# The second layer's first query unit is started inside the ternary layer, with its queries in another PSUM bank

## The edit

The queries of unit 0 of the second layer go into the second bank of `psD`, which ternary unit 7's second hidden half leaves free after its GELU, and no longer wait for the last ternary transposes to be copied. Their place in TensorE's list moves up by an output transpose, product 6 and the transposes of unit 7. The six groups of maxima, before in a row in slot (1, 0), are put two at a time between the last ternary steps, in the lists of TensorE and VectorE. Product 7 and the queries of unit 1 keep their work; on TensorE product 7 now stands after four of the six groups and ahead of the queries of unit 1, where it stood after the whole slot. In VectorE's list the low part of the queries of unit 0 moves ahead of ternary residual 6, and ternary residual 7 ahead of the last two maxima and the low part of the queries of unit 1. ScalarE splits off the high part of the queries before the last two output copies and the copies of the last transposes; its slot (1, 0) is unchanged. VectorE's reduction is only moved into a function of its own.

```diff
--- before.py
+++ after.py
@@ -272,6 +272,9 @@
 
         def parts(u):
             return [xTs[:, u, i, :, :] for i in (0, 1)]
+
+        def psq(l, u):
+            return psD2[:, 1, :] if (l, u) == (1, 0) else psQ
 
         block = es.enter_context(nc.Block())
 
@@ -711,7 +714,7 @@
                     i = a_(q[0][:, u % 2, :, :].rearrange("p c r -> p (c r)"), psQ[:, :], ACT.Copy, scale=SW)
                 else:
                     for c in range(DK):
-                        i = a_(q[0][:, u % 2, c, :], psQ[:, c * UR:(c + 1) * UR], ACT.Identity, bias=bqs[:, c:c + 1])
+                        i = a_(q[0][:, u % 2, c, :], psq(l, u)[:, c * UR:(c + 1) * UR], ACT.Identity, bias=bqs[:, c:c + 1])
                 i.then_inc(a["qhi"], 1)
 
             def outputs_hi(l, u):
@@ -961,12 +964,12 @@
             ternary_transposed(6, 1)
             ternary_rounded(7, 0)
             ternary_rounded(7, 1)
+            queries_hi(1, 0)
             ternary_out(3)
             ternary_transposed(7, 0)
             ternary_transposed(7, 1)
             ternary_out(4)
 
-            queries_hi(1, 0)
             attn_slot(1, 0)
             ternary_out(NU - 3)
             attn_slot(1, 1)
@@ -1209,7 +1212,7 @@
                                                q[0][:, u % 2, :, :].rearrange("p c r -> p (c r)"), ALU.mult, ALU.subtract)
                 for c in range(DK):
                     if l == 1:
-                        i = v.scalar_tensor_tensor(q[1][:, u % 2, c, :], psQ[:, c * UR:(c + 1) * UR], bqs[:, c:c + 1],
+                        i = v.scalar_tensor_tensor(q[1][:, u % 2, c, :], psq(l, u)[:, c * UR:(c + 1) * UR], bqs[:, c:c + 1],
                                                    q[0][:, u % 2, c, :], ALU.add, ALU.subtract)
                 i.then_inc(a["qlo"], 1)
 
@@ -1223,21 +1226,26 @@
                 v.tensor_tensor(o32[:, u % 2, :, :].rearrange("p j (h d) -> p j h d", h=H), banks[:, :, :, 0:HD],
                                 rec[:, :, :].unsqueeze(3).to_broadcast([128, 2, H, HD]), ALU.mult).then_inc(a["norm"], 1)
 
+            def maxima(l, s, r):
+
+                a = A[l]
+                j, k = divmod(r, 3)
+                n = 6 * s + r
+                hn = (6, 6, 4)[k]
+                dve.wait_ge(a["pm"], n + 1)
+                if r == 0:
+                    ge(dve, a["pmT"], s - 1)
+                pairs = mx[:, s % 2, j * H:(j + 1) * H].rearrange("p (e q) -> p q e", e=2)
+                v.tensor_reduce(pairs[:, MP[k][0]:MP[k][1]:MP[k][2], :],
+                                psBE[:, n % 2, 0:hn * KEYS].rearrange("p (q e k) -> p q e k", e=2, k=KEYS),
+                                AX.X, ALU.max).then_inc(a["mx"], 1)
+
             def attn_slot(l, s, ln):
 
                 a = A[l]
                 for r in range(6):
-                    j, k = divmod(r, 3)
                     if s < NU:
-                        n = 6 * s + r
-                        hn = (6, 6, 4)[k]
-                        dve.wait_ge(a["pm"], n + 1)
-                        if r == 0:
-                            ge(dve, a["pmT"], s - 1)
-                        pairs = mx[:, s % 2, j * H:(j + 1) * H].rearrange("p (e q) -> p q e", e=2)
-                        v.tensor_reduce(pairs[:, MP[k][0]:MP[k][1]:MP[k][2], :],
-                                        psBE[:, n % 2, 0:hn * KEYS].rearrange("p (q e k) -> p q e k", e=2, k=KEYS),
-                                        AX.X, ALU.max).then_inc(a["mx"], 1)
+                        maxima(l, s, r)
                     if r == 0 and 0 <= s - 3 < NU:
                         divide(l, s - 3)
                     if r == (1 if s < NU else 0) and 0 <= s - 4 < NU:
@@ -1462,12 +1470,18 @@
             ternary_inverse(7)
             ternary_stats(5)
             ternary_scale(7)
+
+            queries_lo(1, 0)
             ternary_residual(6)
+            maxima(1, 0, 0)
+            maxima(1, 0, 1)
             ternary_stats(6)
-
-            queries_lo(1, 0)
-            attn_slot(1, 0, 3 * NU)
+            maxima(1, 0, 2)
+            maxima(1, 0, 3)
             ternary_residual(NU - 1)
+            maxima(1, 0, 4)
+            maxima(1, 0, 5)
+            queries_lo(1, 1)
             ternary_stats(NU - 1)
             keys_high(1, 2)
             attn_slot(1, 1, 3 * NU)
@@ -1684,7 +1698,7 @@
                     ge(pe, a["xTl"], u - 5)
                 for c in range(DK):
                     for k in range(DK):
-                        i = mm(psQ[:, c * UR:(c + 1) * UR], (wqp, wq1p)[l][:, k, c * 128:(c + 1) * 128], xTf[:, u, k, :],
+                        i = mm(psq(l, u)[:, c * UR:(c + 1) * UR], (wqp, wq1p)[l][:, k, c * 128:(c + 1) * 128], xTf[:, u, k, :],
                                start=(c == 0 and k == 0), stop=(c == k == DK - 1))
                 i.then_inc(a["pq"], 1)
 
@@ -1800,8 +1814,9 @@
                     if l == 1:
                         pe.wait_ge(s_const, C_IDM)
                         pe.wait_ge(s_bias, 2)
-                        pe.wait_ge(F["hTc"], 2 * NU)
                         pe.wait_ge(F["gelu"], 2 * NU)
+                if (l, u) == (1, 1):
+                    pe.wait_ge(F["hTc"], 2 * NU)
 
             def ternary_hidden(u, j):
 
@@ -1972,16 +1987,23 @@
             ternary_transposed(6, 1)
             pe.wait_ge(s_vo, 16)
             ternary_out_transposed(2)
+            before(1, 0)
+            queries(1, 0)
             ternary_out_transposed(3)
             ternary_product(6)
             ternary_transposed(7, 0)
             ternary_transposed(7, 1)
+            maxima(1, 0, 0)
+            maxima(1, 0, 1)
             ternary_out_transposed(4)
-
-            before(1, 0)
-            queries(1, 0)
-            attn_slot(1, 0)
+            maxima(1, 0, 2)
+            maxima(1, 0, 3)
             ternary_product(NU - 1)
+            before(1, 1)
+            queries(1, 1)
+            maxima(1, 0, 4)
+            maxima(1, 0, 5)
+            shifts_transposed(1, 0)
             ternary_out_transposed(NU - 3)
             attn_slot(1, 1)
             ternary_out_transposed(NU - 2)
```

## What the kernel has to compute

```python
x = x + jnp.tanh(g_xattn[0]) * _L0_xattn_ref(_layernorm(x, axis=-1), ctx_1024, L0_xattn_w_q, ...)
x = x + jnp.tanh(g_ffn[0]) * _L0_ffn_ref(_layernorm(x, axis=-1), L0_ffn_w1, L0_ffn_w2)
x = x + jnp.tanh(g_xattn[1]) * _L1_xattn_ref(_layernorm(x, axis=-1), ctx_1024, ctx_1024, fside_BxSxS2_0, L1_xattn_Wq, ...)
x = x + jnp.tanh(g_ffn[1]) * _L1_ffn_ref(_layernorm(x, axis=-1), L1_ffn_router_w, ...)

# _L0_ffn_ref: both products on quantised activations and ternary weights
h = jax.nn.gelu(_bitlinear(x, w1), approximate=False)
return _bitlinear(h, w2)

# _L1_xattn_ref: 16 heads of 16
q = (query @ Wq.T + bq) * d ** (-0.5)
k = key_ @ Wk.T + bk
scores = jnp.einsum('bhqd,bhkd->bhqk', q, k)
distance_bias = -jnp.log(distances + 1e-09) * jnp.abs(distance_scaling)
scores = scores + distance_bias[:, None, :, :]
attn = jax.nn.softmax(scores, axis=-1)
```

## The kernel as it stood

| what | value |
|---|---|
| time, median of 3 runs | 394.14 us (392.86 to 394.95) |
| the profiled execution's own time | 391.66 us |
| its span | 389.9 us |
| mean granted TensorE clock | 0.964 |
| busy share of the span: PE, DVE, ACT, POOL | 84%, 73%, 72%, 59% |
| chain that ended last: PE, ACT, DVE, issue | 41%, 24%, 19%, 11% |
| busy us of PE, DVE, ACT in 190 to 195 us | 2.90, 1.61, 2.15 of 5.00 |
| the same in 195 to 200 us | 3.54, 3.31, 0.84 of 5.00 |
| the same in 200 to 205 us | 3.30, 3.40, 2.35 of 5.00 |
| the same in 220 to 232 us | 11.98, 6.76, 10.72 of 12.00 |

### Its profile

The page is one execution under the profiler, slowest core; times in us unless marked ns, Lnnn a source line. Parts: engine busy times, 40 slices in busy tenths (PEclk is TensorE's granted clock), DMA queues, the critical chain, the costliest instruction groups (busy, mean ns, idle before and its releaser), DMA issues.

```text
span 389.9 us, 8914 instructions
## 1 busy us (share of the span) xinstructions
PE 325.9 (84%) x3222; PEld 266.4 (68%) x3222; DVE 286.1 (73%) x684; ACT 282.0 (72%) x516; POOL 231.1 (59%) x405
## 2 busy tenths in 40 slices
PE   2877888787887587697777999999898899999992
PEld 2556767666765454465556888777787799888882
DVE  5877879776799999779566555788746558766667
ACT  4474799889887799999735789767679667555540
POOL 2565775767696323668827657556874276555442
PEclk9995799999899899989999999999999999999997
DMA  8797556101100005000451212222000000000001
GB/s 225 170 160 132 150 131 171 42 7 38 43 16 9 2 0 82 0 2 0 168 133 23 69 39 53 52 54 55 3 2 2 2 2 29 29 29 27 29 29 54
DMA packets 22963, 22.02 MB, mean 56 GB/s; under 512 B 4487, under 2 KB 22280, under 8 KB 22843
## 3 DMA queue, kind: packets, MB, share of 16 engines
q1 hardware_dynamic: 22920, 21.45, 23.0%
HBM read 10.34 MB, written 2.10 MB: 32 GB/s over the span
## 4 chain that ended last, share of the span: by engine, by line
PE 41%; ACT 24%; DVE 19%; issue 11%; POOL 3%; DMA 1%; ACTq 0%; SPq 0%; POOLq 0%; DVEq 0%
PE psA L1888 10%; PE psA L1687 5%; PE psBE L1872 5%; PE psD L1872 4%; ACT wspace L845 3%; DVE mx L1238 3%; PE psD L1596 3%; ACT pp_hi L774 3%; ACT p L765 2%; PE psA L1671 2%; PE psBE L1622 2%; ACT space L837 2%; DVE st L1001 2%; ACT space L830 2%; ACT p L837 2%
## 5 line engine op out<-in xcount | busy, mean ns | idle before, releaser
L496 POOL TENSOR_TENSOR pp_lo<-p,pp_hi 124x512 f16<-124x512 f32 x80 | 96.8, 1231 | 38.8 <-ACT pp_hi L774 38.7
L1238 DVE TENSOR_REDUCE mx<-psBE 128x6 f32<-128x462 f32 (+1 forms) x96 | 54.6, 582 | 26.3 <-PE psBE L1622 26.0
L405 POOL TENSOR_TENSOR lns<-lns,mhalf 128x2 f32<-128x2 f32 x39 | 28.5, 730 | 74.2 <-DVE lns L1006 73.6
L765 ACT ACTIVATE p<-psD 124x512 f32<-124x512 f32 x80 | 47.6, 595 | 27.4 <-PE psD L1596 26.8
L774 ACT ACTIVATE pp_hi<-p 124x512 f16<-124x512 f32 x80 | 50.4, 630 | 0.2
L1596 PE MATMUL psD<-qb,ktb 98*124 98x256 f16 (+1 forms) x256 | 48.6, 288 | 2.2 <-ACT p L765 1.6
L1596 PEld LDWEIGHTS psD<-qb,ktb 98*124 98x124 f16 (+1 forms) x256 | 32.3, 143 | 7.2 <-ACT p L765 3.5
L1622 PE MATMUL psBE<-kt_hi,q_hi 128*128 128x154 f16 (+2 forms) x160 | 34.3, 284 | 3.0 <-ACT mT L756 2.2
L1322 DVE TENSOR_TENSOR pp_lo<-space,pp_hi 128x512 f16<-128x512 f32 x32 | 25.5, 820 | 13.6 <-ACT space L867 13.5
L1888 PE MATMUL psA<-ew_hi,pp_lo 128*128 128x256 f16 x128 | 34.9, 273 | 0.0
L1888 PE MATMUL psA<-ew_hi,pp_hi 128*128 128x256 f16 x128 | 34.9, 273 | 0.0
(11 more groups left out here) (210 smaller groups left out, 991.5 us busy)
## 6 DMA issues: line engine op xcount, KB each, us to landing
qb<-q_hi SPq DMA_DIRECT2D x32, 128.0 KB
xs<-in_x SPq DMA_DIRECT2D x8, 256.0 KB, 5.2
qb<-q_lo SPq DMA_DIRECT2D x16, 128.0 KB
tw_raw<-in_tw SPq DMA_DIRECT2D x2, 1024.0 KB, 5.6
space<-in_ew SPq DMA_DIRECT2D x2, 1024.0 KB, 6.6
out<-space SPq DMA_DIRECT2D x7, 256.0 KB, 2.1
ktb<-km SPq DMA_DIRECT2D x6, 248.0 KB, 5.8
qb<-bT_lo SPq DMA_DIRECT2D x8, 104.0 KB
```

Of the source, the lines that this page charges most:

```text
L496: nc.gpsimd.tensor_tensor(pl[:, u % 2, 2 * r:2 * r + 2, :], p32[:, n % 4, :, :], ph[:, u % 2, 2 * r:2 * r + 2, :], ALU.subtract).then_inc( ...
L765: a_(p32[:, n % 4, :, :], psD[n % 2][0:KR, :].rearrange("p (t r) -> p t r", t=2), ACT.Exp, scale=1.0 / SSC).then_inc(a["exp"], 1)
L1238: v.tensor_reduce(pairs[:, MP[k][0]:MP[k][1]:MP[k][2], :], psBE[:, n % 2, 0:hn * KEYS].rearrange("p (q e k) -> p q e k", e=2, k=KEYS), AX. ...
```

## On the chip

Change in run time: -1.5%.

| kernel | median, us | range, us | executions |
|---|---|---|---|
| before, first comparison | 393.5 | 391.36 to 394.95 | 4 |
| after, first comparison | 387.76 | 386.94 to 389.54 | 4 |
| before, second comparison (beside the first four experiments) | 393.09 | 390.99 to 394.61 | 24 |
| before, third comparison (beside the unused queries) | 393.15 | 391.53 to 394.74 | 17 |

The ratio after to before is 0.9854, with a 95% interval of 0.9817 to 0.9891: 1.5% faster, 5.7 us by the medians. The profiled execution of the changed kernel took 389.54 us, the slowest of its four, and has a span of 387.8 us and a granted clock of 0.958; the one of the kernel before took 391.66 us, at 0.964.

A forecast was written before the change was run, and what follows sets the result against it. Between 190 and 205 us a serial chain, not a full engine, was taken to bound the kernel. Reordering ends it at 200.0 instead of 204.96 us: 4.9 us less, 0.3 us kept back, giving 389.5 us (387.6 to 392.0).

The forecast's parts named there:

- Nearly all of it reaches the end: Pipeline behind the chain: same order, TensorE full, so nearly all of the 4.9 us was expected to reach the end.
- Early queries: Unit 0's queries, about 1.75 us, fill TensorE's 2.41 us gap before 185.21 us; ScalarE splits them by about 189.0 us.
- Interleaving: From 191.9 us TensorE runs groups 2 and 3, product 7 (1.76), unit 1's queries (1.73), groups 4 and 5: about 196.2 us.
- The sum: Durations along the new chain put slot (1, 1)'s first maximum at 200.0 us, where it was 204.96 us: 4.9 us less.
- The shift rows' DMA: Issued about 198.2 us as expert weights and query blocks finish loading; unit 0's scores wait for it, 0.3 us kept back.
- The level: Whole kernel: 389.5 us, range 387.6 to 392.0 us, with chance 0.85 of being faster by over 0.5%.

The follow-up runs named there:

- the first four experiments: Against the kernel before: only the queries' bank changed (ratio 1.0007), only queries moved early (0.9942), only maxima and product 7 interleaved (0.9967), full change repeated (0.9860).
- four partial variants: Kernel before with only the queries' bank changed (392.79 us), only queries early (390.96 us), only product 7 interleaved (392.19 us), or unused queries in the gap (392.85 us).

## Review

### Why the prediction was right, and what its sum left out

**The main cause.** Between the last ternary rounding and the first maximum of slot (1, 1) of the second attention no engine was full; the kernel ran through one serial chain there, 19.08 us long in the first profile of the kernel before. The change reorders that chain to 14.45 us, the same in both profiles of the changed kernel, and the stage behind it took 26.93 us in the kernel before and after alike, so the 4.63 us reach that stage whole. Measured were 387.76 us against 393.5 us, a ratio of 0.9854 (0.9817 to 0.9891), and 0.9860 (0.9823 to 0.9897) in a second comparison.

**Nearly all of it reaches the end: right.** The prediction said so because TensorE is full behind the chain. From the last roundings to the end the changed kernel took 199.97 and 199.96 us in its two profiles, the kernel before 204.02 us in its first: 4.05 of the 4.63 us arrive. Of the rest, 0.5 us is lost near 300 us, where in both profiles of the changed kernel, and in none of six profiles of other kernels (the kernel before twice, and four partial variants), the granted clock fell to half for about 3.4 us; a group of four transposes behind a 1.47 us gap took 0.97 and 0.94 us there and 0.66 us elsewhere. The kernel with the early queries alone doesn't have the fall. Whether it belongs to the change is not shown.

**Early queries: right.** The prediction put unit 0's queries into TensorE's 2.41 us gap ahead of ternary product 6, so that ScalarE could split them right after its last rounding. That happened: ScalarE's split now stands 2.42 us behind the start of its last roundings (190.25 against 187.83 us) and not 7.29 us (193.17 against 185.88 us), and the queries are off the chain. With the early queries alone the chain was 16.25 us long, 2.83 us less, and the kernel took 390.96 us against 393.09 us (ratio 0.9942, 0.9918 to 0.9966).

**Bank or place: the place.** With only the bank changed and every order kept, the kernel took 392.79 us against 393.09 us, ratio 1.0007 (0.9981 to 1.0032). Dropping the wait on the shared bank is what permits the move and is worth nothing measurable alone. In its profile ScalarE's split still stands behind its copies; the chain, 18.65 us, was 1.54 us shorter than in the profile of the kernel before that has a slow product 6 too, and the next stage was 1.67 us longer, with the granted clock at 0.50 between 208 and 210 us.

**Interleaving: right.** The prediction has product 7 run between the score groups, ahead of the last two, and no longer behind all six and the shifts. From the early queries alone to the full change the chain went from 16.25 to 14.45 us, 1.80 us. Alone, with the queries late, it was worth a third of a per cent (392.19 against 393.09 us, ratio 0.9967, 0.9947 to 0.9987). So the two parts together give more than the sum of each alone. The chains show most of the reason: behind ScalarE's split the interleaving alone saves 0.75 us (11.04 against 11.79 us). With the early queries alone the statistics of unit 6 stand on the chain for 1.24 us ahead of the first maxima; the full change puts them behind the first two maxima, and they are off the chain. No kernel moved those statistics alone.

**The sum: close.** Counted from the last roundings, the prediction had the first maximum of slot (1, 1) at 14.1 us; it came at 14.45 us. Product 7 was expected at 192.3 us and started at 192.36 us once the 1.95 us by which that execution ran late are taken off. Of the missing 0.3 us, about 0.15 us had gathered by the end of the last two maxima (197.46 us on that scale, 197.3 us in the prediction), and the last small step of the statistics took 0.41 us on the chain, where it had taken 0.17 us before.

**The shift rows' DMA: no cost.** 0.3 us were kept back for it. It was issued at 200.44 us, and the scores began at 203.16 us, directly behind a score group of the maxima that VectorE had released: the chain has no DMA in it, so the scores waited for nothing but the order of their engine. That the forecast gain of 4.6 us (4.9 less 0.3) equals the 4.63 us of the chain is luck: the 0.3 us stood for a wait that did not come, and a chain 0.3 us longer than its sum took its place.

**The level: what was left out.** The prediction was 389.5 us, 1.7 us above the result and inside its range. About 0.6 us of that is the start: the sum was taken from a median of 394.14 us of three runs, and the comparison had 393.5 us. The other 1.1 us is the gain, 4.6 us in the sum and 5.74 us between the medians. The mis-sized step took a gain from one profile of an unusually fast execution. That execution had taken 391.66 us at a mean granted clock of 0.964, and only 3 of 41 later executions of the kernel before reached that clock, at 390.99, 391.53 and 391.62 us. In a second profile of it, at 0.956 and 393.08 us, product 6, behind the 2.41 us gap, took 3.31 us instead of 1.92 us at a granted clock of 0.66 between 185 and 190 us, and the chain took 20.19 us. Against that profile the change shortens the chain by 5.74 us and not 4.63, the rest being a product 6 at full speed. In four profiles with the gap open, product 6 was slow in three (3.31, 3.52 and 3.27 us); in the four with it filled, never (1.92 us each time). Eight profiles are few: that the filled gap is what keeps it fast is likely, and not shown.

The Trainium skill, in "TensorE: Matmul & The Clock Gate", section "What's actually happening", says that the array runs at half or at full rate by how busy it has lately been, and its note adds that how many matmuls run at half rate at the start of one and the same kernel differs from run to run. These traces agree, and show the same in the middle of a kernel: the same program, with the same 2.41 us gap, had the half rate behind it in one profile and not in the other.

**What stays open.** Whether those 1.1 us are part of the measured gain is not settled. The kernel before with unused query products in the gap had a fast product 6 and a chain of 19.07 us, but took 392.85 us against 393.15 us (ratio 0.9995, 0.9972 to 1.0018), and in its profile the clock also fell 20 us later, where the next stage took 1.66 us more. The kernel with only the queries' bank changed had a fall at both places, so the later one does not need a filled gap. Both came after a pause of 2.27 us on TensorE in slot (1, 1), ahead of the third score group. Two of the five profiles with that pause had the fall (only the bank changed, and unused products), and none of the three in which product 7 is moved (the changed kernel twice, the interleaving alone) and the pause is 1.2 to 1.4 us; whether the shorter pause spares the changed kernel is not tested. The chain's 4.63 and 5.74 us both lie inside the intervals of the two comparisons (0.9854 and 0.9860), which span about 4 to 7 us. What arrives at the end of the profiles is 4.05 us against the first profile of the kernel before, at the lower edge of those intervals, and 5.26 us against the second.

### What to carry to other kernels

Where two pipelined stages meet, every engine can be under-used while a serial chain of small steps sets the time. Look for the first step of the next stage that can fit a gap on its engine, ask which shared buffer alone ties it to the old place, and move it on all engines of the chain; the buffer without the move gave nothing (ratio 1.0007). Subtract a gain read in one profile only from executions like the profiled one: here that execution was 1.4 us faster than a later median of 24 (393.09 us) and 2.5 us faster than the median of three that the sum started from. Against the second profile it was shorter by 1.11 us in the chain and by 1.36 us in an earlier stretch, with less time at half clock in each, and it had reached that stretch 1.02 us later.

### What the runs showed of the hardware

- A group of 16 matmuls behind a 2.4 us gap on TensorE took 1.92 us in one execution and 3.31 us in another of the same kernel; eight products whose result nobody reads, put into the gap, went with 1.92 us. I had taken durations from one profile as fixed.
- A full clock at one place says nothing of the next: with those unused products the granted clock fell to 0.51 between 206 and 208 us, where the first profile of the kernel before had 1.00, and the kernel gained nothing. The kernel with only the bank changed had a slow group at the first place (3.52 us) and 0.50 between 208 and 210 us.
- Half rate came behind a gap of 1.47 us too, in one kernel only: four transposes near 300 us took 0.97 and 0.94 us in the two profiles of the changed kernel, with the granted clock at 0.57 over the 4 us from 300 us in the first, and 0.66 us behind the same gap in the six others.
- Positions of the same early event (ternary residual 0) lay between 138.35 and 141.64 us in eight profiles, in kernels alike up to there, and the next stretch took 32.1 or 33.5 us in seven of them. Lengths between events close to the change repeat to 0.01 us where the clock is the same; spans don't.
